# The later chunk's transfers issued by GpSimd, and gates spread as three bf16 parts

### Which function is being tuned?

```python
xn = _layernorm(x)                                   # x: (8, 2048, 2048)
# recurrent part
r = sigmoid(xn @ Wa.T + ba); i = sigmoid(xn @ Wx.T + bx)
a = exp(-8 * softplus(-Lam) * r)
u = sqrt(1 - a**2) * (i * xn)
h[t] = a[t] * h[t-1] + u[t]                          # a scan over the tokens
# routed low-rank part: 8 experts of rank 64, the best one is taken
probs = softmax(xn @ Wr.T + br); e = argmax(probs)
y = (xn @ A[e].T) @ B[e].T / 64 * max(probs)
out = x + h + y
```

### What was edited?

The stores of pairs ("keep") move from SyncE's program to GpSimd's, and the landings ("land") from ScalarE's to GpSimd's; in the plan both stand behind the build step whose residues GpSimd writes. Gates: each is split into three bf16 parts whose sum is the float32 value (128 x 96 for a block), TensorE turns them (4 matmuls with a bf16 identity) into 24 rows, ScalarE copies these to SBUF, and one bf16 matmul with a 24 x 128 table of ones and zeros spreads them to the 128 rows of a pair of experts. Before, VectorE copied the gates of two experts to 128 x 512 in float32 and four float32 matmuls with the identity turned them. The gates of the second block stand one item earlier.

```diff
         q = AT[c, 0, "P1"]
-        put(before, q, "gates", c, 1)
+        put(before, q - 1, "gates", c, 1)
+        put(before, q - 1, "turn", c, 0)
+        put(before, q + 1, "turn", c, 1)
         for n in range(8):
-            put(after, q + n - 1, "rows", c, n)
             put(before, q + n, "gated", c, n)
...
-            put(before, r + 3, "keep", s, 0)
-            put(before, r + 3, "keep", s, 1)
-            put(before, r + 5, "keep", s, 2)
-            put(before, r + 5, "keep", s, 3)
+            put(late, r + 1, "keep", s, 0)
+            put(late, r + 1, "keep", s, 1)
+            put(late, r + 3, "keep", s, 2)
+            put(late, r + 3, "keep", s, 3)
             if kt < 7:
-                put(late, r + 4, "land", s + 1)
+                put(late, r + 3, "land", s + 1)
...
+    GT = [ch[12 + tb][:].bitcast(BF16)[0:24, 0:512] for tb in range(2)]
+    WHO = pa[:, 2560:2816].bitcast(BF16)
...
# TensorE
             elif k == "gated":
                 c, n = a
-                q.wait_ge(dve_g["rows", c, n])
+                tb, kb = GATED[n]
+                q.wait_ge(act_g["turn", c, tb], dve_x["who"])
                 q.wait_ge(dve_g["gated", c, n - 2] if n > 1 else dve_g["lt", c, n])
+                tensor.matmul(bank[GB[n % 2]][:], WHO[0:24, ks(kb)], GT[tb], start=True,
+                              stop=True, skip_group_check=True).then_inc(
+                    pe_gate.up("rows", c, n), 1)
+            elif k == "turn":
+                c, tb = a
+                q.wait_ge(dve_g["parts", c, tb], act_g["logits", c, tb], dve_x["identh"])
                 for j in range(4):
-                    mm = tensor.matmul(bank[GB[n % 2]][:, ks(j)], GX[n % 2][:, ks(j)], ident[:],
-                                       start=True, stop=True, skip_group_check=True)
-                mm.then_inc(pe_gate.up("rows", c, n), 1)
+                    mm = tensor.matmul(bank[RB[tb]][0:24, ks(j)], g3[tb][:, j * 24:j * 24 + 24],
+                                       identh[:], start=True, stop=True, skip_group_check=True)
+                mm.then_inc(pe_gate.up("turn", c, tb), 1)
...
# ScalarE; its "land" is gone
+            elif k == "turn":
+                c, tb = a
+                q.wait_ge(pe_gate["turn", c, tb])
...
+                scalar.activation(GT[tb], bank[RB[tb]][0:24, :], AF.Copy).then_inc(
+                    act_g.up("turn", c, tb), 1)
...
# VectorE; its "rows" (the copy to 128 x 512) is gone
+        vector.tensor_copy(third(tb, 0), g4(g_g[tb])).then_inc(dve_g.up("part", c, tb, 0), 1)
...
+        vector.tensor_tensor(g4(g_c2), g4(g_g[tb]), third(tb, 0), ALU.subtract).then_inc(
+            dve_g.up("rest", c, tb), 1)
...
+        vector.tensor_copy(third(tb, 1), g4(g_c2)).then_inc(dve_g.up("part", c, tb, 1), 1)
...
+        vector.tensor_tensor(third(tb, 2), g4(g_c2), third(tb, 1), ALU.subtract).then_inc(
+            dve_g.up("parts", c, tb), 1)
...
# GpSimd; SyncE's "keep" and ScalarE's "land" are gone, with the same waits
+            elif k == "keep":
+                s, m = a
+                hh, kt, slots = s // 8, s % 8, SPLITS[m][1]
+                q.wait_ge(act_x["pair", s, m], pool_x["pair", s, m])
+                for n, j in enumerate(slots):
+                    pool.dma_start(xd[j, :, kt, :, hh * 256:hh * 256 + 256],
+                                   PAIR[m % 2][:, n]).then_inc(
+                        pair_out[m % 2][n].up(s, m, by=16), 16)
+            elif k == "land":
...
+                for tb in range(2):
+                    col = 1024 + tb * 512 + hh * 256
+                    src = xT[:, col:col + 256].rearrange("(h k p) n -> k p h n", h=2, k=8)
+                    pool.dma_start(tiles(2 * tb, 1), src[kt]).then_inc(
+                        land_in[tb].up("land", s, by=16), 16)
```

More of the change, by code:

```diff
@@ L287, in program @@
     sel_d = din("selr", [128, 8])
+    of_d = din("of_part", [128, 8])
     out = nc.dram_tensor("out", [D, S], F32, kind="ExternalOutput").ap()
@@ L302, in program @@
     selr = sb("selrf", [128, 8])
+    ofp = sb("of_part_s", [128, 8])
+    identh = sb("identh", [128, 128], BF16)
+    g3 = [sb(f"g3_{tb}", [128, 96], BF16) for tb in range(2)]
     brb = sb("brbf", [128, 32])
@@ L399, in program @@
           (3, 1): ch[7][:], (2, 0): ch[8][:], (3, 0): ch[9][:]}
-    LG, GX = (ch[10], ch[11]), (ch[12], ch[13])
+    LG = (ch[10], ch[11])
+    GT = [ch[12 + tb][:].bitcast(BF16)[0:24, 0:512] for tb in range(2)]
+    WHO = pa[:, 2560:2816].bitcast(BF16)
     SG = [ch[14][:].bitcast(BF16), ch[15][:].bitcast(BF16)]
@@ L453, in g4s, with third @@
         return bass.AP(t, o, [[32, 128], [8, 4]])
+    def third(tb, p):
+        return bass.AP(g3[tb], 8 * p, [[96, 128], [24, 4], [1, 8]])
     def hilo(q):
@@ L601, in sync_program @@
                 load(*a)
[L602 to L609, removed]
             elif k == "reload":
@@ L670, in y @@
                     elif kb == 0:
-                        q.wait_ge((act_g["logits", c, 0], act_g["logits", c, 1],
+                        q.wait_ge((act_g["turn", c, 0], act_g["turn", c, 1],
                                    dve_g["gated", c, 6], dve_g["gated", c, 7])[blk])
@@ L909, in scalar_program @@
                 for t, d, name in ((lam, lam_d, 0), (selr, sel_d, 0), (brb, brb_d, 0),
-                                   (ba, ba_d, 0), (bx, bx_d, 0), (ident, id_d, "ident")):
+                                   (ba, ba_d, 0), (bx, bx_d, 0), (ofp, of_d, 0),
+                                   (ident, id_d, "ident")):
                     scalar.dma_start(t[:], d).then_inc(id_in.up(name, by=16), 16)
@@ L986, in scalar_program @@
                                  ).then_inc(st_in[j].up("later", n, by=16), 16)
[L987 to L999, removed]
             elif k == "build":
@@ L1016, in scalar_program @@
                     act_g.up("logits", c, tb), 1)
+            elif k == "turn":
+                c, tb = a
+                q.wait_ge(pe_gate["turn", c, tb])
+                if c:
+                    q.wait_ge(dve_r["sx", 0, 7, 3], y_out[3][0, 7])
+                else:
+                    q.wait_ge(*split_of(0, 3, 7))
+                scalar.activation(GT[tb], bank[RB[tb]][0:24, :], AF.Copy).then_inc(
+                    act_g.up("turn", c, tb), 1)
             elif k == "gates":
@@ L1270, in vector_program @@
                     dve_x.up("signs"), 1)
+                vector.tensor_copy(identh[:], ident[:]).then_inc(dve_x.up("identh"), 1)
+                vector.tensor_copy(
+                    WHO[0:24, :].rearrange("p (e r) -> p e r", e=8),
+                    bass.AP(ofp, 0, [[8, 24], [1, 8], [0, 64]])).then_inc(dve_x.up("who"), 1)
                 q.wait_ge(wr_in["wr"], act_x["router"])
@@ L1341, in vector_program @@
                 gates(vector, q, *a)
[L1342 to L1354, removed]
             elif k == "gated":
@@ L1408, in gates @@
                                     ALU.mult).then_inc(dve_g.up("gates", c, tb), 1)
+        q.wait_ge(dve_g["gates", c, tb])
+        if c:
+            q.wait_ge(pe_gate["turn", 0, tb])
+        vector.tensor_copy(third(tb, 0), g4(g_g[tb])).then_inc(dve_g.up("part", c, tb, 0), 1)
+        q.wait_ge(dve_g["part", c, tb, 0])
+        vector.tensor_tensor(g4(g_c2), g4(g_g[tb]), third(tb, 0), ALU.subtract).then_inc(
+            dve_g.up("rest", c, tb), 1)
+        q.wait_ge(dve_g["rest", c, tb])
+        vector.tensor_copy(third(tb, 1), g4(g_c2)).then_inc(dve_g.up("part", c, tb, 1), 1)
+        q.wait_ge(dve_g["part", c, tb, 1])
+        vector.tensor_tensor(third(tb, 2), g4(g_c2), third(tb, 1), ALU.subtract).then_inc(
+            dve_g.up("parts", c, tb), 1)
     def pool_program(pool):
@@ L1437, in pool_program @@
                          "pair", s, m)
+            elif k == "keep":
[7 more added lines that the diff above has]
+            elif k == "land":
+                s = a[0]
+                hh, kt = s // 8, s % 8
+                if kt == 0:
+                    q.wait_ge(pe_spread[hh, 1])
+                else:
+                    q.wait_ge(*[done["pair", s - 1, m] for m in (2, 3)
+                                for done in (act_x, pool_x)])
+                for tb in range(2):
[3 more added lines that the diff above has]
+                        land_in[tb].up("land", s, by=16), 16)
             elif k == "gated":
@@ L1531, in _prep_shared @@
         "selr": selr,
+        "of_part": np.pad(np.tile(np.eye(8, dtype=f32), (3, 1)), ((0, 104), (0, 0))),
     }
```

### Where does the old version spend its time?

One profiled execution on the slowest core, in us unless ns is written; L12 is line 12 of the kernel. 1 busy time (PEld: TensorE's weight loads), 2 busy tenths in 40 slices (PEclk: granted clock), 3 DMA queues, 4 the chain that ended last, 5 costly groups with the idle time before them and its releaser, 6 DMA issues.

```text
span 1677.1 us, 22937 instructions; the slowest of 8 cores (1658.8 to 1677.1 us)
## 1 busy us (share of the span) xinstructions
PE 1600.0 (95%) x7360; PEld 728.5 (43%) x7360; DVE 991.2 (59%) x1027; ACT 701.7 (42%) x960; POOL 802.0 (48%) x414
## 2 busy tenths in 40 slices
PE   7879999999799999999999899999999999999997
PEld 3334444444344444444444355444444444444443
DVE  1785627577575848686855343646464655555556
ACT  3544335453435343635352224444444444444442
POOL 1694344456454736665743435444444444443431
PEclk9989999999999999999999899999999999999998
DMA  9005355455545434546469603333233333332331
GB/s 272 35 26 127 80 116 157 135 160 148 135 135 157 135 111 129 167 132 184 121 210 296 208 8 120 113 101 114 101 113 107 110 111 112 103 120 98 123 112 51
DMA packets 109589, 213.55 MB, mean 127 GB/s; under 512 B 10528, under 2 KB 51872, under 8 KB 107680
## 3 DMA queue, kind: packets, MB, share of 16 engines
q1 hardware_dynamic: 81584, 157.38, 30.8%
q10 hardware_dynamic: 27888, 54.71, 12.0%
HBM read 176.40 MB, written 35.65 MB: 126 GB/s over the span
## 4 chain that ended last, share of the span: by engine, by line
PE 65%; DVE 13%; DMA 8%; issue 7%; ACT 3%; POOL 2%; SPq 1%; ACTq 1%; DVEq 0%; POOLq 0%
PE pb L726 54%; PE pb L675 7%; DMA pa<-xT 3%; DMA ring<-hgd 2%; PE pb L745 2%; PE pb L738 1%; DVE pa L1242 1%; POOL ring L1414 1%; DVE ch L1118 1%; DVE wf L1189 1%; DVE ch L1129 1%; DMA wf<-wu 1%; DVE pa L1235 1%; DVE pa L1245 1%; DVE ch L1086 1%
## 5 line engine op out<-in xcount | busy, mean ns | idle before, releaser
L726 PE MATMUL pb<-xs,ring 128*128 128x512 f16 x6048 | 1335.1, 382 | 25.8 <-POOL ring L1414 19.0
L726 PEld LDWEIGHTS pb<-xs,ring 128*128 128x128 bf16 x6048 | 593.8, 98 | 748.9 <-issue 52.9
L1414 POOL TENSOR_TENSOR ring<-wf,ring 128x1024 bf16<-128x1024 f32 x244 | 573.4, 2355 | 658.8 <-ACT ring L1056 650.5
L1056 ACT ACTIVATE ring<-wf 128x1024 bf16<-128x1024 f32 x244 | 254.3, 1048 | 194.5 <-DVE wf L1222 48.0
L1086 DVE TENSOR_TENSOR ch<-ch,pb 128x512 f32<-128x512 f32 x96 | 65.8, 686 | 321.0 <-PE pb L726 226.9
L675 PE MATMUL pb<-ring,btb 128*128 128x512 bf16 x768 | 179.1, 384 | 11.4 <-DMA ring<-hgd 11.4
L834 ACT ACTIVATE ch<-pb 128x512 f32<-128x512 f32 x104 | 61.7, 593 | 246.9 <-PE pb L726 243.6
L675 PEld LDWEIGHTS pb<-ring,btb 128*128 128x128 bf16 x768 | 75.7, 99 | 105.2 <-issue 17.3
L1414 POOL TENSOR_TENSOR pa<-pa 128x512 f16<-128x512 f32 x64 | 90.9, 1440 | 61.5 <-ACT pa L901 61.5
L1110 DVE TENSOR_TENSOR ch<-ch 128x512 f32<-128x512 f32 x64 | 72.7, 1136 | 46.9 <-ACT ch L861 41.2
L1118 DVE SCALAR_TENSOR_TENSOR ch<-ch 128x512 f32<-128x512 f32 x64 | 57.1, 892 | 56.9 <-ACT ch L807 56.9
(11 more groups left out here) (116 smaller groups left out, 965.0 us busy)
## 6 DMA issues: line engine op xcount, KB each, us to landing
wf<-wu SPq DMA_DIRECT2D x142, 512.0 KB, 4.5
ring<-hgd ACTq DMA_DIRECT2D x64, 512.0 KB, 4.4
out<-ch SPq DMA_DIRECT2D x64, 256.0 KB, 3.5
ch<-xT SPq DMA_DIRECT2D x62, 256.0 KB, 6.4
xd<-pa SPq DMA_DIRECT2D x112, 128.0 KB, 2.7
xs<-xd SPq DMA_DIRECT2D x14, 1024.0 KB, 15.9
aux<-btu SPq DMA_DIRECT2D x32, 256.0 KB, 5.3
pa<-xT ACTq DMA_DIRECT2D x32, 256.0 KB, 4.9
```

The costliest lines, as they stand in the source:

```text
L726: mm = tensor.matmul(bank[b][:], w[:, ks(kt)], xc(j, kt, lo_x), start=(start and kt == 0 and n == 0), stop=(stop and kt == 7 and n == 2), ...
L1056: scalar.activation(hilo(i)[0], wb[ROLE[c, u][SOURCE[name]]], AF.Copy).then_inc(act_w.up("hi", i), 1)
L1414: pool.tensor_tensor(dst, src, hi, ALU.subtract).then_inc(mark.up(*key_of), 1)
```

### What were the times without the change?

| what | value |
|---|---|
| time, median of 3 runs | 1680.23 us (1675.31 to 1700.53) |
| the profiled execution: time, span | 1678.69 us, 1677.1 us |
| spans of the eight cores | 1658.8 to 1677.1 us |
| busy: TensorE, VectorE, GpSimd, ScalarE | 1600.0, 991.2, 802.0, 701.7 us |
| from 320 to 845 us (the later chunk is built): TensorE, VectorE, GpSimd, ScalarE busy | 501.2, 368.2, 305.4, 235.5 of 525 us |
| TensorE's granted clock in that stretch | 0.98 |

### Did it help?

Slower: a run takes 2.3% more time than it did.

The changed kernel takes 1716.54 us (median of 4 runs, 1714.26 to 1763.94) against 1678.42 us of the kernel before on the same chip: a ratio of 1.023, 95% interval 1.0214 to 1.0245. It is slower. Some executions of any kernel here run at a lower granted clock on one die and take longer: the ratios leave them out, and on the chip of the first three experiments many runs of the kernel before were of this kind, which widens the intervals there.

A forecast was written before the change was run, and what follows sets the result against it. The prediction took TensorE to bound the kernel, busy 1600.0 of 1677.1 us. It summed 10 us from the gates and 8 from the transfers to 18, so 1662 us, 8 times in 10 between 1640 and 1692.

The forecast's parts named there:

- What bounds the kernel: Whole kernel: TensorE, busy 1600.0 of 1677.1 us; work counts if in its stream or delaying what it waits for.
- The gates: Gate spread and turns: net some 9.5 us leave TensorE's stream; with fewer waits about 15, of which 10 are summed.
- the 0.22 reckoned: Gate spread in TensorE's stream: one bf16 matmul of 512 columns costs 0.22 us, so 16 cost 3.6.
- VectorE's copy of the rows: TensorE's waits for the VectorE copy of gate rows: 6 us of 8.2 counted as won.
- that way of losing it: Gates' gain of about 15 us: earlier weights may take back a third.
- The transfers: the price of an issue: 144 issues on GpSimd, priced by the medians of other queues (405 and 475 ns): 61 us.
- On an engine busy 305 of 525 us there, which idle time covers: GpSimd where the later chunk is built: its idle time covers the 61 us of issues.
- the way to the slower side that the prediction named: Issues of 1.5 us or more fill GpSimd; residues about 3 us late at most builds, near 1710; slower by over 2%: 0.11.
- The lead of three items: Weight residues on GpSimd: some 13 us of lead covers the about 3 us delay from four stores and two landings.
- The gain hoped for on SyncE and ScalarE: Weight loads and fetches no longer behind waits for pairs: 8 us from TensorE's waits for residues (19.0) and hidden rows (11.4).

The follow-up runs named there:

- the first three experiments: Gates change alone against the kernel before, 1673.44 us; changed kernel plus GpSimd waits behind stores, 1750.97; gates alone plus ordinary GpSimd work at the issues' places, 1725.22.

### Why was the prediction wrong?

The main cause: the 144 transfers issued by GpSimd. With the gates' change alone, and the transfers on their old engines, the kernel took 1673.44 us, 0.9951 of the kernel before on the same chip; with both parts it takes 1716.54, 1.023 of it. In the stretch where the later chunk is built, rows of issues with residues behind them hold VectorE's operations up (21 of them, 95 us in sum; none before), and they put the residues themselves off; TensorE waits for both. The prediction gave 1662 us (1640 to 1692) and only 0.11 to slower.

**What bounds the kernel** was read rightly: TensorE, and whatever it waits for. From 320 to 980 us TensorE waits 65.6 us after the change, and 24.7 with the gates alone. The waits also cost clock: between the same two items, the first of which starts at some 365 us in either kernel, the same 2284 matmuls keep TensorE busy for 509.7 us at a granted clock of 0.964, against 499.0 us at 0.987.

**The gates** were foreseen in kind: 10 us net were counted. Measured alone, the ratio of 0.9951 is some 8 us, with an interval (0.9898 to 1.0005) that reaches no gain at all, so neither the size nor the gain itself is clear of noise. One spread fell from 0.89 to 0.31 us of TensorE's stream, not to the 0.22 reckoned. Of the 8.2 us for which TensorE waited for VectorE's copy of the rows, 6 were counted as won; with the gates alone 4.7 came back as waits for the turned gates (3.9 for ScalarE's copy, 0.8 for VectorE's parts). In the first chunk most of a lead of 5.8 us was lost again at once to a wait of 4.0 us for the next weight residue, and nothing is left of it when the builds have begun. The prediction had named that way of losing it.

**The transfers: the price of an issue** was mis-sized: 61 us in all, from the medians of 405 and 475 ns on SyncE and ScalarE. On GpSimd an issue takes 0.72 us, some 104 us in all.

**"On an engine busy 305 of 525 us there, which idle time covers"** is the step that failed. After the change GpSimd is busy 350 of 525 us and never full, and the kernel is slower all the same; the way to the slower side that the prediction named (a GpSimd busy 520 of 525 us) isn't what happened. Its loss of about 3 us a build did come, but with issues of 0.72 us and mostly through VectorE, so that its 1710 us is near is luck. Idle time on average was taken for slack at the moment of use. The lead of three items was taken as 13 us; measured in the trace before (start of a product's first matmul less the end of its residue on GpSimd, the 87 products that start between 325 and 880 us), it is 5.6 us in the median, and for a tenth of them under 2.6. A burst of three to six issues (2.2 to 4.4 us) exceeds that often. A run bears it out: ordinary GpSimd work in place of the issues, at the same places and with the transfers on their old engines, made TensorE wait 27.2 us for residues in this stretch (10.7 without that work) and took 1725.22 us, 1707.16 in the one run in which every core had a granted clock of 0.97 or more. That work took 146 us of GpSimd, so it shows the way of the loss and not its size.

**What the prediction missed altogether** is VectorE, and in the changed kernel that is the larger share: of 41 us more waiting, 28 are for VectorE (the sums that take a product out of its bank, and the diagonal matrices with which the second half of the builds begins), 11 for residues (24 and 12 of 37 in the mean of the eight cores). 21 VectorE operations were held 2.3 to 6.7 us, 95 us in sum; the kernel before has none over 2 us. Each of the 21 lies in an unbroken run of GpSimd (gaps under 0.06 us) that holds an issue. The run that separates this from late residues has the issues moved behind the weight residues: residues were then in time (5.6 us of waiting), 21 stops of 71 us in sum stayed, and the kernel took 1710.81 us. The opposite test, a pause of GpSimd behind the stores, left 8 stops and 7.0 us of waiting for the sums, and took 1750.97 us because TensorE now waited 64.0 us for residues. So the 104 us on GpSimd are paid by one way or the other, and no place in the plan that was tried is free of both.

**The gain hoped for on SyncE and ScalarE** was counted as 8 us and can't be credited to the moved issues. TensorE's wait for fetched hidden rows fell from 11.4 to 3.3 us (from 6.1 to 2.9 in the mean of the eight cores from 320 to 980 us), but with the gates alone it had already fallen to 1.1 us in that stretch (1.4 in the mean). The wait for residues, where the rest was to be won, rose from 19.0 to 35.3 us.

Left open: what the loss would be with only one of the two mechanisms; late sums also delay weights and thereby residues, so the sums of waits are a division by the last releaser, not by cause.

### What carries over to other kernels?

Before work is moved to an engine that looks half idle, measure how early its results are ready where they are used, per use and not on average: here a tenth of the residues had under 2.6 us to spare on an engine busy 58% of the time. Transfers issued by GpSimd cost it 0.72 us each here, in its own order, and with elementwise work queued behind them VectorE was held up as well; in this kernel SyncE and ScalarE were the better place for these transfers. When two engines share something, look at the longest durations of the one for which nothing was changed.

### What did the runs show of the hardware?

An issue on GpSimd doesn't stop whatever VectorE does beside it. In the changed kernel four stores and two landings are issued from 780.30 us, and VectorE's operations that begin beside them take their usual time; the next one, which begins 0.25 us behind the first residue, is stopped (two answers of the timeline, GpSimd's and VectorE's):

```profile
780.30 2.98 POOL L1453 DMA_DIRECT2D xd<-pa  x4
783.28 1.45 POOL L1467 DMA_DIRECT2D pa<-xT  x2
784.76 4.21 POOL L1424 TENSOR_TENSOR ring<-wf,ring 128x1024 bf16<-128x1024 f32 x2
...
781.64 0.69 DVE L1093 TENSOR_TENSOR ch<-ch,pb 128x512 f32<-128x512 f32 x1
782.25 0.68 DVE L1125 SCALAR_TENSOR_TENSOR ch<-ch 128x512 f32<-128x512 f32 x1
783.04 1.22 DVE L1136 TENSOR_TENSOR_SCAN ch<-ch 128x512 f32<-128x512 f32 x1
...
785.01 4.52 DVE L1153 TENSOR_TENSOR ch<-ch 128x512 f32<-128x512 f32 x1 [0.17 <-DVE ch L1150]
```

But a stop mostly begins before a residue runs. On each of the eight cores 18 of the 21 held operations begin while an issue still runs, at most 1.9 us before the last issue of the row ends, and stay held through the residues behind it. The addition of 6.65 us under the result is one: it begins at 374.52, and 1.88 us of issues pass before the first residue at 376.40, where it needs 0.69. About as many operations that begin as late in a row of issues take their usual time; what decides, no run here shows. None of the 21 reads PSUM, and the 81 VectorE operations of the trace shown that do, between 300 and 900 us, are never over 0.04 us longer than their shortest.

Residues that follow an issue without a gap no longer take turns with VectorE. Of the weight residues that begin between 320 and 900 us, 48 of 90 took over 2.3 us in the kernel before (the shortest is 2.11). In the changed kernel it is 16 of the 29 that have no issue ahead of them in their unbroken run of GpSimd, and 1 of the 55 that have one. Why an issue changes this, no run here shows. The Trainium skill (SBUF — State Buffer, "SBUF: two separate sides") says that a VectorE instruction with two SBUF inputs and a GpSimd instruction that reads SBUF exclude each other, and that the first has the port for its whole instruction. The traces without issues agree (no operation held for over 2 us, about one residue); behind an issue the measurement goes beyond it, with VectorE held before a residue runs and then through two and three of them (6.65 us above, through two).

The stores and landings also move in fewer packets from GpSimd: the queues of SyncE and ScalarE lose 39,024 packets, GpSimd's has 7,936 for the same 23.1 MB. A store lands in 2.4 us (median) instead of 2.7, but with the stores on SyncE and only the gates changed it is 2.3.
